# A flamingo block on one core: the loads and splits of the beginning, and the passage from the FFN to the second attention, in another order

### What does this kernel compute?

```python
x = x + tanh(g_xattn[0]) * attn0(ctx, ctx, layernorm(x))           # one head, softmax over 128 keys
x = x + tanh(g_ffn[0])   * mx_ffn(layernorm(x), gate, up, down)    # inputs rounded to fp6, weights to fp4, blocks of 32
x = x + tanh(g_xattn[1]) * gqa(layernorm(x), ctx, wq, wk, wv, wo)  # 32 query heads, 8 key/value heads of 128, rotary
x = x + tanh(g_ffn[1])   * lora_ffn(layernorm(x))                  # dense plus 8 sparsemax-weighted LoRA experts
```

### What was edited?

In the first block all of the context is loaded ahead of the key and value weights, and the third FFN weight tile behind them. The low part of the context is computed by VectorE as bank minus high part; before, TensorE subtracted the high part in the bank and ScalarE copied the rest out. The absolute values and scales of the first weight tiles stand at other places in the lists. In the second block the steps behind the last sequence are written out in a new order: one query unit between each two parts of the last block, the split of the first output weights (four heads) moved there from the third block, and a small exponential run ahead. In the third block the value split stands ahead of the first step, and query unit 4 is computed, swapped and multiplied by the sine there too. The output-weight splits of the first group lie in another buffer, and wb_hi and wb_lo in buffers of their own.

```diff
+                    for b in range(4):
                         sp.dma_start(ctx_sb[:, b, :], ctx_in[b]).then_inc(s_ctx[b], 16)
                     load_w(1)
-                    load_w(2)
-                    for b in range(2, 4):
+                    for b in range(4, B):
                         sp.dma_start(ctx_sb[:, b, :], ctx_in[b]).then_inc(s_ctx[b], 16)
                     sp.dma_start(x_res[:, 1, :], x[1]).then_inc(s_x[1], 16)
                     load_kv(0)
-                    for b in range(4, B):
-                        sp.dma_start(ctx_sb[:, b, :], ctx_in[b]).then_inc(s_ctx[b], 16)
...
 
-                    magnitudes(0)
-                    def split_ctx_lo(b):
-                        act.wait_ge(s_ctrem, b + 1)
-                        act.activation(xT_lo[:, :, b * P:(b + 1) * P], by_chunk(b_ctx[b % 4][:, :]), ACT.Copy).then_inc(s_ctlo, 1)
...
                     for t in range(STEPS):
                         if t < 2:
                             for b in range(4 * t, 4 * t + 4):
                                 split_ctx(b)
-                            for b in range(4 * t, 4 * t + 4):
-                                split_ctx_lo(b)
+                        if t == 0:
+                            magnitudes(0)
                         if t < B:
                             need(act, s_xT, t)
                             ln_apply(act, x_res[:, t, :], xn[:, :])
+                        if 0 <= t - 1 < B:
+                            x_hi(t - 1)
                         if t == 1:
                             split_k()
+                            x_lo(0)
+                            magnitudes(1)
                             split_v(0)
-                        if 0 <= t - 1 < B:
-                            b = t - 1
-                            act.wait_ge(s_xT, b + 1)
-                            need(act, s_sim, b)
-                            act.activation(xb_hi[:, :, :], by_chunk(bt[:, :]), ACT.Copy).then_inc(s_xhi, 1)
                         if 0 <= t - 2 < B:
                             b = t - 2
...
-                    for t in (0, 1):
+                    def split_ctx_lo(b):
+                        dve.wait_ge(s_cthi, b + 1)
+                        toks = slice(b * P, (b + 1) * P)
+                        dve.tensor_tensor(xT_lo[:, :, toks], by_chunk(b_ctx[b % 4][:, :]), xT_hi[:, :, toks].bitcast(F32),
+                                          ALU.subtract).then_inc(s_ctlo, 1)
+
+                    def all_scales(t):
                         block_max(t)
                         inverse_scale(t, scale(t, exponents(t)))
+
+                    all_scales(0)
                     for t in range(STEPS):
                         b2, b3, u, w = t - 2, t - 3, t - KV0, t - W0
                         if t == T_IN:
...
+                            for b in range(4 * t, 4 * t + 4):
+                                split_ctx_lo(b)
+                        if t == 0:
+                            all_scales(1)
                         if t == 1:
                             split_k_lo()
                             split_v_lo(0)
+                            all_scales(2)
                         if 0 <= u < UNITS:
 
...
-                            pe.wait_ge(s_minus, 1)
-                            for b in range(4 * t, 4 * t + 4):
-                                pe.wait_ge(s_cthi, b + 1)
-                                less_high(pe, b_ctx[b % 4], xT_hi[:, :, b * P:(b + 1) * P]).then_inc(s_ctrem, 1)
...
+                        if s >= 2:
                             ln_root(pool, 1)
+                    inner_back(B - 1)
+                    sin_part(pool, 0)
+                    ln_root(pool, 1)
+                    wo_first_lo(0)
+                    wo_first_lo(1)
+                    sin_part(pool, 1)
+                    wo_first_lo(2)
+                    ln_root(pool, 1)
+                    sin_part(pool, 2)
+                    wo_first_lo(3)
+                    sin_part(pool, 3)
...
-                                cos_part(dve, u, b_u[u])
-                            rotate(dve, u, 0, u)
+                    inner_round(B - 1)
+                    cos_part(dve, 0, b_u[0])
+                    residual(B - 2)
+                    rotate(dve, 0, 0, 0)
+                    cos_part(dve, 1, b_u[1])
+                    rotate(dve, 1, 0, 1)
+                    residual(B - 1)
+                    for u in (2, 3):
+                        cos_part(dve, u, b_u[u])
+                        rotate(dve, u, 0, u)
...
+                    output_lo(B - 4)
+                    act.wait_ge(s_wofirst, 16 * R)
+                    for h in range(R):
+                        act.activation(wo_hi0[:, h, :], wo_first[h], ACT.Copy).then_inc(s_wohi, 1)
+                    swap(act, 0, b_u[0])
+                    output_norm(B - 3)
+                    output_hi(B - 3)
+                    inner_from_psum(B - 1)
+                    output_norm(B - 2)
+                    swap(act, 1, b_u[1])
+                    output_lo(B - 3)
+                    act.activation(exp_first[:, :], neg_half[:, :], ACT.Exp)
+                    output_hi(B - 2)
+                    output_norm(B - 1)
+                    swap(act, 2, b_u[2])
+                    output_lo(B - 2)
+                    swap(act, 3, b_u[3])
+                    output_hi(B - 1)
                     output_lo(B - 1)
...
+                    output_rest(B - 4)
+                    queries_first(0)
+                    down(B - 2)
+                    transpose_output(B - 3)
+                    transpose_inner(B - 1)
+                    queries_first(1)
+                    output_rest(B - 3)
+                    down(B - 1)
+                    transpose_output(B - 2)
+                    queries_first(2)
+                    output_rest(B - 2)
+                    queries_first(3)
+                    transpose_output(B - 1)
                     output_rest(B - 1)
 
...
-                ahead = (4, 5) if isinstance(k, int) and j == 0 and not last else (j + 5,)
                 return [(WIN * k + i, b_q[i % 2], i % 8 // 4, i % 4, 8 * k + 4 * (i // 8) + i % 4 + 1)
-                        for i in ahead if not (last and i > LAST)]
+                        for i in (j + 5,) if not (last and i > LAST)]
+
+            UNIT_4 = (4, b_q[0], 1, 0, 1)
 
             def splits(k, j, last):
...
-                def split_first():
-
-                    for h in range(R):
-                        pool.wait_ge(s_wohi, h + 1)
-                        pool.tensor_tensor(wo_lo[:, 0, h, :], wo_first[h], wo_hi[:, 0, h, :].bitcast(F32), ALU.subtract)\
-                            .then_inc(s_wolo, 1)
-
-                run_steps(pool, step, split_first)
+                sin_part(pool, UNIT_4[0])
+                run_steps(pool, step)
 
             @blk.scalar
             def _(act):
                 def wo_split(w, h, par):
                     act.wait_ge(s_woraw[h % 2], 8 * w - 8 * (h % 2) - 16)
-                    act.activation(wo_hi[:, par, h, :], wo_raw[:, h % 2, :], ACT.Copy).then_inc(s_wohi, 1)
+                    act.activation(wo_hi[par][:, h, :], wo_raw[:, h % 2, :], ACT.Copy).then_inc(s_wohi, 1)
 
                 def exps(n):
                     act.wait_ge(s_mx, n + 1)
...
-                def split_first():
-                    act.wait_ge(s_wofirst, 16 * R)
-                    for h in range(R):
-                        act.activation(wo_hi[:, 0, h, :], wo_first[h], ACT.Copy).then_inc(s_wohi, 1)
-
-                run_steps(act, step, split_first)
+                swap(act, UNIT_4[0], UNIT_4[1])
+                run_steps(act, step)
                 for g in range(2):
                     act.wait_ge(s_hT, g + 1)
...
                         mask_and_max(n, j % 2, j % 8)
+                    if j == 0:
+                        u, src, half, h, _w = UNIT_4
+                        cos_part(dve, u, src)
+                        rotate(dve, u, half, h)
                     if with_output(j, last):
...
-                run_steps(dve, step, v_first)
+                v_first()
+                run_steps(dve, step)
                 for b in range(B):
                     lora(b)
...
                     pe.matmul(b_l[b % 4][:, :], hwT[:, b % GRP, :], lb, start=True, stop=True).then_inc(s_lora, 1)
 
+                queries(pe, *UNIT_4)
                 run_steps(pe, step)
                 for b in range(GRP):
```

More of the change, by code:

```diff
@@ L108, in build @@
         s_qmm, s_qswap, s_qt1, s_qt2, s_qrot = (sem(n) for n in ("s_qmm", "s_qswap", "s_qt1", "s_qt2", "s_qrot"))
+        s_wohi, s_wolo = sem("s_wohi"), sem("s_wolo")
+        wo_hi0 = split1[:, 0, :].rearrange("p (h n) -> p h n", h=R)
+        wo_lo0 = split1[:, 1, :].rearrange("p (h n) -> p h n", h=R)
         def by_seq(ap):
@@ L409, in _ @@
                     sp.dma_start(x_res[:, 0, :], x[0]).then_inc(s_x[0], 16)
-                    for b in range(2):
+                    for b in range(4):
```

(104 more changed lines are left out.)

52 lines of the change are left out of this document (12 added, 40 removed).

### What does the profiler show before the change?

How to read it: one execution, slowest core, us unless ns; L and a number is a source line. 1 busy time by engine, 2 the same in 40 slices (tenths; PEclk the granted TensorE clock), 3 DMA queues, 4 the chain that set the end, 5 groups by cost and what they waited for, 6 DMA issues and landing times.

```text
span 854.1 us, 12573 instructions
## 1 busy us (share of the span) xinstructions
PE 762.6 (89%) x3904; PEld 604.8 (71%) x3912; DVE 636.6 (75%) x1202; ACT 465.0 (54%) x1168; POOL 331.2 (39%) x298
## 2 busy tenths in 40 slices
PE   2799988666668887999999999999999999998998
PEld 2577866542334566888888888888888888887875
DVE  4489999937887637778777777777877778768755
ACT  3656645433343566665665656656656566655520
POOL 2356666325675535322333223332233322334320
PEclk9699998969997998999999999999999999999999
DMA  8633342133000020301213102103103102200002
GB/s 294 218 124 111 122 136 93 74 120 126 1 2 0 1 75 9 115 25 58 67 26 87 44 18 86 49 13 88 48 13 111 37 1 62 50 0 1 1 2 99
DMA packets 52246, 55.71 MB, mean 65 GB/s; under 512 B 7576, under 2 KB 33304, under 8 KB 52192
## 3 DMA queue, kind: packets, MB, share of 16 engines
q1 hardware_dynamic: 52192, 55.09, 20.4%
HBM read 44.59 MB, written 10.49 MB: 64 GB/s over the span
## 4 chain that ended last, share of the span: by engine, by line
PE 59%; DVE 2%; ACT 1%; issue 1%; POOL 1%; POOLq 0%; ACTq 0%; DVEq 0%
PE c_o L181 7%; PE c_o L180 7%; PE c_q L179 7%; PE c_o L179 7%; PE c_q L181 7%; PE c_q L180 7%; PE c_s L1551 6%; PE c_pt L1558 3%; PE c_ot L179 2%; PE c_ot L181 2%; PE c_ot L180 2%; PE c_o L1679 0%; DVE stats L209 0%; DVE x_res L1419 0%; PE c_q L1632 0%
## 5 line engine op out<-in xcount | busy, mean ns | idle before, releaser
L1259 POOL TENSOR_TENSOR pn<-pr,rinv 128x512 f32<-128x512 f32 x64 | 66.6, 1041 | 327.2 <-DVE rinv L1400 327.2
L1305 ACT ACTIVATE pr<-sc_m,nmax 128x128 f32<-128x128 f32 x256 | 99.7, 391 | 80.1 <-DVE nmax L1395 80.1
L179 PE MATMUL c_o<-wo_hi,oT_hi 128*128 128x512 f32 x256 | 101.5, 396 | 2.1 <-DVE oT_lo L1414 2.1
L181 PE MATMUL c_o<-wo_hi,oT_lo 128*128 128x512 f32 x256 | 101.7, 397 | 0.0
L180 PE MATMUL c_o<-wo_lo,oT_hi 128*128 128x512 f32 x256 | 101.2, 395 | 0.0
L179 PE MATMUL c_q<-xT_hi,split 128*128 128x512 f32 x240 | 100.9, 421 | 0.0
L181 PE MATMUL c_q<-xT_hi,split 128*128 128x512 f32 x240 | 95.3, 397 | 0.0
L180 PE MATMUL c_q<-xT_lo,split 128*128 128x512 f32 x240 | 94.5, 394 | 0.0
L151 DVE TENSOR_TENSOR r_cos<-c_q,tab 128x512 f32<-128x512 f32 x60 | 41.5, 691 | 63.4 <-ACT r_swap L141 63.4
L146 POOL TENSOR_TENSOR r_sin<-r_swap,tab 128x512 f32<-128x512 f32 x64 | 82.6, 1291 | 10.2 <-ACT r_swap L141 9.2
L1323 ACT ACTIVATE oT_hi<-c_ot 128x512 fp32r<-128x512 f32 x64 | 38.3, 599 | 87.9 <-PE c_ot L181 87.8
(11 more groups left out here) (284 smaller groups left out, 1953.0 us busy)
## 6 DMA issues: line engine op xcount, KB each, us to landing
raw<-in_L_xattn_wq_dram SPq DMA_DIRECT2D x32, 256.0 KB, 4.3
wo_raw<-in_L_xattn_wo_dram SPq DMA_DIRECT2D x28, 256.0 KB, 2.7
kt_scratch<-k_rot SPq DMA_DIRECT2D x16, 256.0 KB, 2.1
v_scratch<-v_out SPq DMA_DIRECT2D x16, 256.0 KB, 2.5
raw<-kt_scratch SPq DMA_DIRECT2D x8, 512.0 KB, 3.6
raw<-v_scratch SPq DMA_DIRECT2D x8, 512.0 KB, 5.0
raw<-in_L_ffn_w_down_dram SPq DMA_DIRECT2D x8, 344.0 KB, 3.8
raw<-in_L_ffn_w_gate_dram SPq DMA_DIRECT2D x10, 256.0 KB, 4.0
```

Source lines behind the costliest of these rows:

```text
L179: pe.matmul(out_ap, lhs[0], rhs[0], start=start, stop=False)
L181: return pe.matmul(out_ap, lhs[1], rhs[0], start=False, stop=stop)
L1259: pool.tensor_tensor(pn[:, :, :], pr[:, :, :], rinv[:, :].unsqueeze(2).broadcast_to([P, R, S]), ALU.mult).then_inc(s_nrm, 1)
L1305: last = act.activation(pr[:, h, :], sc_m[:, h, :], ACT.Exp, bias=nmax[:, 1, h:h + 1], scale=L1_SCALE, accum_out=rsum[:, h:h + 1])
```

### How fast was the old version?

| | |
|---|---|
| median of 3 runs (lowest to highest) | 856.89 us (855.12 to 858.15) |
| the profiled execution: its time, its span | 855.91 us, 854.1 us |
| busy: TensorE, VectorE, ScalarE, GpSimd | 762.6, 636.6, 465.0, 331.2 us |
| TensorE busy in 0 to 25, 25 to 50, 50 to 75 us | 9.83, 18.77, 23.62 us |
| TensorE busy in 310 to 320, 320 to 340 us, granted clock 0.83 in both | 8.12, 14.86 us |
| mean of one exponential, one normalisation, one rotary product of VectorE | 391, 1041, 691 ns |

### What was predicted before the run?

TensorE was taken as busiest overall, but the two changed stretches as bound by waits around it, with VectorE nearly full to 150 us. 856.9 - 5 (beginning) - 8 (passage) = about 844 us, range 837 to 852.

### Faster or slower?

The kernel now needs 0.87% less time.

The changed kernel takes 849.09 us (median of 4, 848.07 to 849.85) against 856.56 before (median of 4, 855.12 to 858.15): a ratio of 0.9913, 95% interval 0.9898 to 0.9928, or 7.5 us less. The profiled execution took 849.85 us, with a span of 848.0. The time lies inside the forecast range of 837 to 852; the forecast gain was 12.6 us.

What follows compares the result with a forecast made beforehand.

Steps and rivals of the forecast that it cites:

- the beginning: First block: from 75 to 100 us the stage ends earlier only by what VectorE can do sooner; 5 us expected.
- the passage: From FFN to second attention: splits and one query unit leave the fill before the third step's scores; 8 us expected.
- the first key product: First block, at 37.24 us before: can start some 9 to 12 us sooner, but that is not the gain.
- the late context loads: First block: context blocks 4 to 7, issued behind 2 MB of weights, now precede them; transposes, split, product 9-12 us sooner.
- The eight subtractions given to VectorE: First block: about 0.7 us each (5.5 us), falling to VectorE in time in which it mostly idled.
- the fill: Second attention's start, first to third step's scores: 19 us before; two scores, two units, one softmax latency left, about 10 us.
- the payback: End of FFN: the reordered tail should roughly repay the 2.8 us of the fifth query unit ahead of the first step.
- The forecast's reason: End of FFN: the tail pays back since rounding of the last block no longer waits behind a rotation.
- The feared case: VectorE passes on its added 5.5 us and the last FFN blocks delay the first step: 862 us; slower given 0.05.

### Why was the prediction right in kind and too large?

The gain has two parts of about equal size, and both lie in VectorE's in-order list: in the beginning a wait of 3.71 us for the first scores went away, and in the passage to the second attention work that stood ahead of what TensorE waits for. With the beginning of the change alone, the kernel took 852.46 us for 856.08 (3.6 us less). Putting the value split and the first output-weight split back behind the first attention step took the changed kernel from 849.09 to 852.21 us (3.1 us). The whole change gives 7.5 us, where 12.6 were forecast; the 0.8 us between the sum and the whole is small beside the spread of single executions of one kernel (1.3 to 4.0 us).

**The beginning: the size was nearly right (5 us forecast, 3.6 measured by the medians, 4.2 by the trace at the end of the FFN), the cause was too narrow.** The forecast held that VectorE carries the first block, so that what the first key product moved would not be the gain; it was not. The product moved 9.6 us, VectorE's maximum for the first sequence 4.1, the first FFN product 4.4. The forecast named the late context loads as what held the stage. With the loads alone put back in their old order, the changed kernel still took 849.85 us. What held it was one wait of VectorE, 3.71 us, for the first scores of the first attention. Those waited in ScalarE's list, where the first sequence's x stood behind eight weight copies. Moving that x (its high part ahead of all eight copies, its low part ahead of the last four), and nothing else, took the kernel before from 856.67 to 852.96 us; loading the context earlier, and nothing else, to 851.13. Each ends the same wait, so the two do not add: at VectorE's maximum for the eighth sequence (102.86 us before) the moved x alone stands at 99.43, the loads alone at 98.09, and the whole change, with both, at 98.22.

**The eight subtractions given to VectorE cost next to nothing in time, as forecast, but the rest of its list did not stay the same.** They fell into time in which it had idled: the loads alone, without them, are only 0.1 us ahead at that maximum. Starting earlier also put its two-operand work beside GpSimd's: the four key subtractions took 3.55 us instead of 2.50, the two value ones 2.36 instead of 1.28, one weight subtraction 2.96 instead of 1.22. These 3.9 us, and the 1.9 us of scales that now stand ahead of the first maximum, took up much of what VectorE had idled.

**The 9.6 us of the first product are mostly TensorE's own list.** The forecast put the transposes, the split and the first product all at 9 to 12 us sooner. The transposes of the second half of the context moved 7.4 us (20.66 to 13.23), the key split 4.3 (28.27 to 23.99), and its end only 3.2 (30.77 to 27.54). Before, the product then stood for 6.5 us more behind the first scores, the same that VectorE waited for; after, it starts as soon as its weights are split.

**The passage: the fill was sized nearly rightly, and the step that failed is the payback (8 us forecast, 3.1 measured).** Query unit 4 (the fifth) was to cost 2.8 us ahead of the first step, "which the reordered FFN tail should roughly pay back". From the first scores to the third it took 18.9 us before and 11.2 after; about 10 was forecast. That is 7.7 us, but the query unit, priced at 12 x 0.23 = 2.8 us, took 4.6, from 308.88 to 313.48 us: eight of its twelve products ran at the lower clock level, about 0.43 us each (granted clock 0.59 in that stretch), behind waits of TensorE of 1.54, 1.91 and 1.84 us at the end of the FFN. The profile before had it already: the unit that stood first there began at 0.43 us a product. And the end of the FFN paid nothing back: from VectorE's last gate product to the start of the attention it is 28.5 us, 28.0 before. The 7.7 us, less 4.7 for the later first scores (4.9 us behind the attention's start, 0.2 before) and 0.6 for the tail, leave 2.4 us by the trace at the third scores, and 2.9 at the fourth (7.1 in all, less the 4.2 of the beginning).

**Why the tail did not shorten.** The forecast's reason was that the rounding of the last block no longer waits behind a rotation. It did come sooner (VectorE's rounding at 286.11 us, 6.1 behind its last gate product; before, 9.6 behind), but the end of the FFN does not hang on it. In the traces of both kernels and of six variants the attention starts 0.28 to 0.29 us behind the end of VectorE's rotation of the fourth query unit, which follows that unit's swap on ScalarE and its sine product on GpSimd. The output-weight split now stands among these: the third unit's rotation took 1.67 us beside it, and the fourth unit's sine product waited for that. With the two splits back behind the first attention step the tail lasted 27.5 us and that rotation took 0.69. With ScalarE's last swaps and copies reordered, so that the third unit's swap came sooner, it lasted 27.4 us and the kernel took 847.42 us, though that median's interval overlaps that of the changed kernel.

**What made the passage faster, then.** Not query unit 4 ahead of the first step nor the exponential run ahead by themselves: with both in place and the two splits back, the kernel took 852.21 us, like the beginning alone. Before, ScalarE's load of its exponential table (1.28 us from 313.02 us) was over 0.97 us before the first maximum came, so it had held nothing up. The passage is faster because VectorE's value split no longer stands ahead of the second step's mask, and GpSimd's 6.01 us of output-weight splits no longer run beside VectorE there. The value split took 1.88 us there and 0.82 where it is now. Beside GpSimd, the rotation ahead of it took 1.71 us for 0.69 and a small scaling behind it 1.02 for 0.17. TensorE's wait behind this work was 5.14 us before, 4.42 with the splits back, 1.09 in the changed kernel. The third scores come 16.1 us behind the attention's start, 19.1 before and 19.8 with the splits back. By these rows more of the gain is the meeting that is avoided than the place in the list; no run moved one split without the other, nor the two without unit 4.

The feared case, VectorE passing on the 5.5 us that it was given, did not occur: at its maximum for the eighth sequence VectorE was 4.6 us ahead.

### What carries over to other kernels?

Where two engines are both nearly full, look for the last wait on the one that carries the stage: two cures of the same wait do not add, and the cheapest may bring most of it (one operand's two copies moved up in a list: 3.7 us here). When work is moved out of a loop's fill, price it where it lands: a query unit put behind TensorE's idling took 4.6 us here and not 2.8, and a split put into the end of the stage before stood on that stage's last chain. Look also at what runs on the other engines at that time: here one split took 1.88 us in one place and 0.82 in another. A list that works in order is shortened by what is taken from between a finished input and the operation that needs it, not by what is taken from the engine's total.

### What was not expected of the hardware?

VectorE's operations on two operands in SBUF took longer, in the rows read here, where GpSimd was already at work on tensors or began in their midst: a subtraction of 128x640 took 0.82 us alone and 1.88 beside GpSimd, a rotation of 128x512 0.69 and 1.71, four key subtractions 2.50 alone, 3.55 and 4.65 beside it. The context subtractions, whose first operand lies in PSUM, took 0.67 to 0.69 us throughout, and the mask's sum with its scores in PSUM 0.68 us beside the same GpSimd splits. It is not always VectorE that is slowed: before, its two value subtractions (1.28 us from 30.69) kept their length while GpSimd's, begun at 31.44 us, took 2.89 us, and 2.51 us with VectorE idle at the end of the FFN. A scaling with one operand in SBUF was stretched too (128x4, 0.17 us alone and 1.02 beside GpSimd). The Trainium skill, page "SBUF — State Buffer", section "Who interferes with whom", says that a VectorE instruction with two SBUF inputs contends with a GpSimd instruction that reads SBUF, and that one with at most one does not, outside the modes in which VectorE uses two ports. These traces agree on the first (1.71 against 0.69 us) and, for the subtractions from PSUM (0.67 to 0.69), on the second; which mode the stretched scaling ran in no run here shows.

The FFN took 96.9 us from its first product to the start of VectorE's last gate product before, 97.1 after, and 98.8 in the profile of the beginning alone, with no change of its own in that stretch. So differences of 1 to 2 us between single executions were read from markers ahead of the FFN or behind it, not across it.
